# Windowed attention beside routed experts: two key blocks merged into 64 score columns, weights masked after the transpose, and a plain final stage

## The edit

In regular turns the mask product is gone; it is kept, in another form, for the first tile of a sequence. A predicated copy puts the later key block's scores over the earlier block's where the later key is visible, so that each query has 64 score columns, one per key slot. The exponentials and the maxima run over 64 columns, two units of 64 share one transpose, and the transposed weights are multiplied twice by a 0/1 window, once for each set of key rows. The values product runs in array tiles of 64 rows by 32 columns and adds up in PSUM. At the end all 64 turns have the same form, and the combination of the 32 groups follows after them on VectorE alone, with the stores issued from ScalarE's queue.

```diff
 # set-up
-        masks = sb("masks", [P, 2, 2, P], BF16)
+        no_keys = sb("no_keys", [P, 2, P], BF16)
+        later = sb("later", [P, WIN])
+        window = sb("window", [P, 2, 2, WIN])
...
 # TensorE: scores
-                for jj in range(HP):
-                    rows = slice(jj % 2 * WIN, (jj % 2 + 1) * WIN)
-                    MM(S[:, jj, :], twice[rows, :, :].rearrange("p e w -> p (e w)"),
-                       masks[rows, 0 if first else 1, :, :].unsqueeze(2).to_broadcast([WIN, 2, DC, P]), start=True, stop=False)
+                if first:
+                    for jj in range(HP):
+                        rows = slice(jj % 2 * WIN, (jj % 2 + 1) * WIN)
+                        MM(S[:, jj, :], onesb[rows, :], no_keys[rows, :, :].unsqueeze(2).to_broadcast([WIN, 2, DC, P]),
+                           start=True, stop=False)
...
 # VectorE: maxima
-                V.tensor_reduce(nmax[:, :], S[:, :, :].rearrange("p j (u k) -> p (j u) k", k=P), AX.X, ALU.max,
+                dve.sem_inc(s["dve_held"], 1)
+                blocks = S[:, :, :].rearrange("p j (u k) -> p (j u) k", k=P)
+                step(V.copy_predicated(blocks[:, :, 0:WIN], later[:, :].bitcast(I32).unsqueeze(1).to_broadcast([P, NU, WIN]),
+                                       blocks[:, :, WIN:P]), cur[0])
+                V.tensor_reduce(nmax[:, :], blocks[:, :, 0:WIN], AX.X, ALU.max,
                                 negate=True).then_inc(s["max_ready"], 1)
...
 # ScalarE: exponentials
-                    ex = nc.scalar.activation(e_sb[:, u, :], S[:, jj, ag * P:(ag + 1) * P], ACT.Exp,
+                    ex = nc.scalar.activation(e_sb[:, jj * DC + ag % DC, ag // DC, :], S[:, jj, ag * P:ag * P + WIN], ACT.Exp,
...
 # TensorE: transpose_exp
-                for u in range(half * NU // 2, (half + 1) * NU // 2):
-                    last = nc.tensor.transpose(S[:, u // 4, (u % 4) * P:(u % 4 + 1) * P], e_sb[:, u, :], ident[:, :])
+                for n in range(NP // 2):
+                    last = nc.tensor.transpose(S[:, 2 * half, n * P:(n + 1) * P],
+                                               e_sb[:, half * NP // 2 + n, :, :].rearrange("p a k -> p (a k)"), ident[:, :])
...
 # VectorE: weights_low, and weights_high alike
-                V.tensor_copy(pT_sb[:, 0:NU // 2, :].rearrange("p u k -> p (u k)"),
-                              S[:, 0:2, :].rearrange("p b c -> p (b c)")).then_inc(s["pT_low"], 1)
+            def in_window(half):
+                wide = [P, 2, NP // 2, P]
+                return V.tensor_tensor(pT_sb[:, :, half * NP // 2:(half + 1) * NP // 2, :],
+                                       S[:, 2 * half, :].rearrange("p (u c) -> p u c", c=P).unsqueeze(1).to_broadcast(wide),
+                                       window[:, :, :, :].rearrange("p b e w -> p b (e w)").unsqueeze(2).to_broadcast(wide), ALU.mult)
...
 # TensorE: values_product
-            for a in range(2):
-                for g in range(DC):
+                for g in range(DC):
+                    for b in range(2):
                         for jj in range(HP):
-                            ag = a * DC + g
                             cols = slice(g * P + jj * 32, g * P + jj * 32 + 32)
-                            last = MM(M[jj * 32:(jj + 1) * 32, ag * P:(ag + 1) * P], (v0, v1)[a][:, cols],
-                                      pT_sb[:, jj * 4 + ag, :], start=True, stop=True)
+                            for a in range(2):
+                                keys = slice(a * WIN, (a + 1) * WIN)
+                                last = MM(S[jj * 32:(jj + 1) * 32, 2 + a, g * P:(g + 1) * P], (v0, v1)[b][keys, cols],
+                                          pT_sb[keys, b, jj * DC + g, :], start=(b == 0), stop=(b == 1))
...
 # VectorE: the end, in place of the mixed one
+            for g in range(GROUPS):
+                dve.wait_ge(gathered[g % OUT], (g // OUT + 1) * 16)
                 if g >= OUT:
                     dve.wait_ge(stored[g % OUT], (g // OUT) * 16)
                 for n in range(GT):
                     tile = g * GT + n
                     last = V.scalar_tensor_tensor(ost[:, g % OUT, n, :], gath(g)[:, n, 0, :], wtop[:, 0, tile:tile + 1],
                                                   xn_all[:, tile, :], ALU.mult, ALU.add)
+                step(last, cur[0])
+                for n in range(GT):
+                    tile = g * GT + n
+                    last = V.scalar_tensor_tensor(ost[:, g % OUT, n, :], gath(g)[:, n, 1, :], wtop[:, 1, tile:tile + 1],
+                                                  ost[:, g % OUT, n, :], ALU.mult, ALU.add)
                 last.then_inc(s["combined"], 1)
...
 # ScalarE: after its last turn
+            for g in range(GROUPS):
+                act.wait_ge(s["combined"], g + 1)
+                nc.scalar.dma_start(ot[:, g * GT:(g + 1) * GT, :], ost[:, g % OUT]).then_inc(stored[g % OUT], 16)
```

More of the change, by code:

```diff
@@ L76, in attention_and_experts @@
         scratch = sb("scratch", [P, 2 * NU * P + 2 * G4])
[L77 to L78 removed]
+        e_sb = scratch[:, 0:NP * P].rearrange("p (u a k) -> p u a k", a=2, k=WIN)
+        pT_sb = scratch[:, NU * P:2 * NU * P].rearrange("p (b u c) -> p b u c", b=2, c=P)
         raw = sb("raw", [P, 2, 1024])
@@ L231, in w_part @@
             return h2[:, 4 * (k - 2):4 * (k - 1), :].rearrange("p f d -> p (f d)")
[L235 to L239, removed]
         def start(engine, name, by=1):
@@ L304, in _ @@
                 turn(e * UE + (UE - 1), True)
-            with sp.Fori(NT - UE, MIXED) as i:
+            with sp.Fori(NT - UE, NT) as i:
                 load_x(i)
@@ L320, in _ @@
                 gather_rows(g)
[L321 to L329, removed]
+            for g in range(GROUPS):
+                sp.wait_ge(s["combined"], g + 1)
                 if g + OUT < GROUPS:
@@ L363, in numbers @@
                 nc.gpsimd.memset(upper[:, :], 1.0)
-                nc.gpsimd.memset(masks[:, :, :, :], 0.0)
+                nc.gpsimd.memset(later[:, :], 1.0)
+                nc.gpsimd.memset(window[:, :, :, :], 1.0)
+                nc.gpsimd.memset(no_keys[:, :, :], 0.0)
                 step(nc.gpsimd.iota(ends_i[:, 0:NE], pattern=[[-1, NE]], base=NE, channel_multiplier=0))
             def mask_half(h):
[L368 to L375, removed]
+                m = slice(h * WIN, (h + 1) * WIN)
+                step(nc.gpsimd.affine_select(out=later[m, :], in_=later[m, :], pattern=[[-1, WIN]], base=0,
+                                             compare_op=ALU.is_ge, fill=0.0, channel_multiplier=1))
+                step(nc.gpsimd.affine_select(out=window[m, 0, :, :], in_=window[m, 0, :, :], pattern=[[0, 2], [-1, WIN]], base=0,
+                                             compare_op=ALU.is_gt, fill=0.0, channel_multiplier=1))
+                step(nc.gpsimd.affine_select(out=window[m, 1, :, :], in_=window[m, 1, :, :], pattern=[[0, 2], [1, WIN]], base=0,
+                                             compare_op=ALU.is_ge, fill=0.0, channel_multiplier=-1))
             def selectors():
-                for h in range(2):
-                    step(nc.gpsimd.tensor_copy(twice[h * WIN:(h + 1) * WIN, :, :],
-                                               ident[h * WIN:(h + 1) * WIN, h * WIN:(h + 1) * WIN].unsqueeze(1).to_broadcast([WIN, 2, WIN])))
+                nc.gpsimd.memset(no_keys[:, 0, 0:WIN], NEG)
                 nc.gpsimd.affine_select(out=upper[:, :], in_=upper[:, :], pattern=[[1, P]], base=0,
@@ L468, in keys_and_x, with turn @@
                 nc.gpsimd.tensor_tensor(xres[:, :], xres[:, :], bo_b[:, :], ALU.add).then_inc(s["xres_ready"], 1)
-            def turn(i, base):
+            def turn(i, base, ahead=2):
                 steps[0] = 0
@@ L473, in turn @@
                 keys_and_x(i)
-                rms_norm(i + 1, base)
-                stage(i + 2)
+                if ahead >= 1:
+                    rms_norm(i + 1, base)
+                if ahead >= 2:
+                    stage(i + 2)
                 expert_rows(i)
-                wait("gT_ps", i + 2)
-                gather(i + 2, base)
+                if ahead >= 2:
+                    wait("gT_ps", i + 2)
+                    gather(i + 2, base)
             turn(0, base0)
-            with pool.Fori(1, MIXED) as i:
+            with pool.Fori(1, NT - 2) as i:
                 turn(i, base0 + i * 3)
[L483 to L511, removed]
+            base0 += (NT - 2) * 3
+            turn(NT - 2, base0, ahead=1)
+            turn(NT - 1, base0, ahead=0)
         @block.scalar
@@ L609, in attention_hi, with turn @@
                 copy(aTh[:, :, :].rearrange("p c t -> p (c t)"), at[:, :]).then_inc(s["aTh_ready"], 1)
-            def turn(e, i, last):
+            def turn(e, i, last, ahead=1):
                 if last:
@@ L615, in turn @@
                 nc.scalar.activation(warm[:, :], minus_half[:, :], ACT.Exp)
-                rows_hi(i + 1)
+                if ahead:
+                    rows_hi(i + 1)
```

(193 more changed lines are left out.)

19 lines of the change are left out of this document (6 added, 13 removed).

## The program it belongs to

```python
# x: 8 x 1024 x 256;  N = 8192 tokens;  H = 16 heads of 16;  W = 64;  8 experts, top 2
xn = _layernorm(x)
# attention: token `row` sees the 64 keys row-63 .. row
q, k = _rmsnorm(q, qn_w), _rmsnorm(k, kn_w)
scores = einsum('bhqd,bhkd->bhqk', q, k) / sqrt(16)
invalid = (col > row) | (row - col >= W)
scores = where(invalid, -inf, scores)
...                       # a term that is constant along a row and drops out of the softmax
out = softmax(scores) @ v;   attn = out @ wo + bo
# experts: the 16384 (token, expert) pairs sorted by expert, cut into 8 equal chunks
h = gelu(einsum('ecd,edf->ecf', chunks, W1));   eo = einsum('ecf,efd->ecd', h, W2)
ffn = zeros(N, 256).at[rev].add(eo * sw[:, None])
return x + attn + ffn
```

## The kernel as it stood

| what | value |
| --- | --- |
| time, median of 3 | 1568.41 us |
| profiled execution: time, span | 1570.39 us, 1568.7 us |
| mean granted TensorE clock | 0.952 of full |
| busy: PE, DVE, ACT, POOL | 90%, 73%, 68%, 64% |
| one steady turn (start of one row maximum to the next, 697.79 to 718.33) | 20.5 us |
| PE busy from 200 to 1380 us | 1164.3 of 1180 us |
| the 60 regular turns end, the mixed end begins | about 1386 us |
| last expert product ends, first gather of results lands | 1441.2, 1453.4 us |
| the steady turn's 32 score products start | 716.77 us |
| two of VectorE's combining steps, 128x256, the last of the run | 0.87 us |
| DMA in all | 102.71 MB |

### Its profile

The page is one execution under the profiler, slowest core; times in us unless marked ns, Lnnn a source line. Parts: engine busy times, 40 slices in busy tenths (PEclk is TensorE's granted clock), DMA queues, the critical chain, the costliest instruction groups (busy, mean ns, idle before and its releaser), DMA issues.

```text
span 1568.7 us, 39905 instructions
## 1 busy us (share of the span) xinstructions
PE 1418.3 (90%) x14096; PEld 1298.5 (83%) x14096; DVE 1145.4 (73%) x1947; ACT 1068.0 (68%) x3246; POOL 1000.2 (64%) x956
## 2 busy tenths in 40 slices
PE   6758999999999999999999999999999999987443
PEld 5737998899989998899889998999899998986332
DVE  6686777877787778777787778777777787732776
ACT  3646777777777777777777777777777776742543
POOL 6306776676666766666677675766766766642773
PEclk9858999999999999999999999999999999999566
DMA  9501101111111002111110111111100121111666
GB/s 299 198 17 45 34 26 57 55 33 33 60 60 33 26 31 80 33 33 33 60 57 27 33 57 57 33 33 60 60 29 28 30 84 34 34 31 57 203 210 211
DMA packets 68560, 102.71 MB, mean 65 GB/s; under 512 B 7592, under 2 KB 50096, under 8 KB 68528
## 3 DMA queue, kind: packets, MB, share of 16 engines
q1 hardware_dynamic: 56240, 68.72, 13.2%
q0 software_dynamic: 12288, 33.57, 7.0%
HBM read 68.71 MB, written 33.55 MB: 65 GB/s over the span
## 4 chain that ended last, share of the span: by engine, by line
PE 66%; DVE 11%; issue 8%; DMA 5%; POOL 4%; ACT 4%; SPq 1%; DVEq 0%; POOLq 0%; ACTq 0%
PE hidden_ps L1101 18%; PE ffn_ps L1152 18%; PE attn_ps L1001 9%; PE scores_ps L1159 6%; PE attn_ps L1177 3%; DMA xy<-normed_rows,toks 3%; PE scores_ps L1138 3%; ACT scratch L598 2%; DVE nmax L862 2%; PE hidden_ps L1087 2%; DVE raw L958 2%; PE scores_ps L1166 1%; PE scores_ps L1093 1%; PE scores_ps L1131 1%; POOL expert_rows L455 1%
## 5 line engine op out<-in xcount | busy, mean ns | idle before, releaser
L598 ACT ACTIVATE scratch<-scores_ps,nmax 128x128 f32<-128x128 f32 x1024 | 358.2, 404 | 14.2 <-DVE nmax L862 14.1
L420 POOL TENSOR_TENSOR rms<-rms,minus_half 128x32 f32<-128x32 f32 x64 | 349.6, 5463 | 5.4 <-POOL rms L419 0.2
L1101 PE MATMUL hidden_ps<-gTh,w1h 128*128 128x256 f32 x1024 | 309.1, 302 | 1.5 <-issue 1.5
L1152 PE MATMUL ffn_ps<-w2h,hh 128*128 128x256 f32 x1024 | 291.0, 284 | 1.7 <-DVE w2l L784 1.7
L1101 PE MATMUL hidden_ps<-gTl,w1h 128*128 128x256 f32 x1024 | 287.0, 280 | 0.0
L1101 PE MATMUL hidden_ps<-gTh,w1l 128*128 128x256 f32 x1024 | 286.6, 280 | 0.0
L1152 PE MATMUL ffn_ps<-w2h,hl 128*128 128x256 f32 x1024 | 284.9, 278 | 0.0
L1152 PE MATMUL ffn_ps<-w2l,hh 128*128 128x256 f32 x1024 | 284.8, 278 | 0.0
L574 ACT ACTIVATE hf<-hidden_ps 128x512 f32<-128x512 f32 x256 | 152.9, 597 | 155.0 <-PE hidden_ps L1101 148.0
L598 ACT ACTIVATION_READ_ACCUMULATOR scratch<-scores_ps,nmax 128x1 f32 x1024 | 250.9, 245 | 0.0
L1101 PEld LDWEIGHTS hidden_ps<-gTh,w1h 128*128 128x128 f32 x1024 | 193.8, 189 | 13.8 <-issue 13.7
(11 more groups left out here) (183 smaller groups left out, 3258.1 us busy)
## 6 DMA issues: line engine op xcount, KB each, us to landing
raw<-in_L_ffn_W_dram SPq DMA_DIRECT2D x32, 512.0 KB, 4.3
xn_all<-in_L_attn_x_dram SPq DMA_DIRECT2D x16, 512.0 KB, 8.9
normed_rows<-xn_all SPq DMA_DIRECT2D x16, 512.0 KB, 5.3
xres<-in_L_attn_x_dram SPq DMA_DIRECT2D x64, 128.0 KB
side<-expert_rows SPq DMA_DIRECT2D x16, 512.0 KB, 4.5
out_dram<-raw SPq DMA_DIRECT2D x32, 256.0 KB, 2.5
hf<-expert_rows SPq DMA_DIRECT2D x8, 512.0 KB, 4.4
xy<-expert_rows SPq DMA_DIRECT2D x8, 512.0 KB, 4.3
```

What stands on the lines that cost most here:

```text
L420: step(nc.gpsimd.tensor_tensor(rms[:, :], rms[:, :], minus_half[:, :].to_broadcast([P, 2 * H]), ALU.pow), base)
L598: ex = nc.scalar.activation(e_sb[:, u, :], S[:, jj, ag * P:(ag + 1) * P], ACT.Exp, bias=nmax[:, u:u + 1], accum_out=lsum[:, u:u + 1])
L1101: return MM(HB[:, q % 2, (f % 2) * UNIT:(f % 2 + 1) * UNIT], (w1h, w1l, w1h)[k][:, c, f * P:(f + 1) * P], (gTh, gTh, gTl)[k][:, c, :], sta ...
L1152: last = MM(FM[:, n * D:(n + 1) * D], h[:, c, rows], w[:, c, :], start=(c == 0 and k == 0), stop=(c == FCH - 1 and k == 2))
```

## A guess before measuring

TensorE and an equally long path through GpSimd's gather bound steady turns. Plain end: combining from 1467 us, plus 82 for groups and 4 for the last store, 1553; less 15 (62 turns at 0.25) gives 1538 us, range 1513 to 1566.

## Timing with the edit

Change in run time: -2.9%.

The changed kernel takes 1524.24 us (median of 4, 1517.97 to 1529.2) against 1568.26 us: ratio 0.9707, 95% interval 0.9656 to 0.9758, so 44 us or 2.9% faster. The profiled execution took 1517.97 us, its span 1516.2 us, so it stands 6 us under the median; sums from the two traces come to 52 us, not 44. Some 5 of the 52 lie ahead of turn 2, where the executions of all kernels here differ by up to 6 us among themselves (the first row maximum starts between 128.9 and 134.8 us).

The account below looks back on a forecast made before the run.

Parts of the forecast that it names:

- 15 for the end and 15 for the merge: Whole kernel: plain end with combining gives 1553 us; merged attention takes off 15 us more over 62 turns, giving 1538.
- The combining after the last turn: After the turns: 32 groups of 0.79 MB at 2.55 us each, 82 us, plus 4 us for the last store.
- The start of the combining: After the last turn: 1386 us plus 61 for turns 60 to 62, about 14 for the last unit, 6 first gather: near 1467.
- The path of GpSimd's gather as the second limit: Steady turns: a path through GpSimd's squares to the last gather is as long as TensorE's, so about half the saving returns.
- The values product: TensorE, each turn: 32 to 64 matmuls, near 1.08 us if row tiles overlap, doubled if not; +0.5 us taken.
- The wait at VectorE: Each turn: the values product will meet a wait at VectorE, so the net gain of 0.35 us is cut to 0.25.
- The mask products: TensorE, seven turns of eight: removed, saving 0.53 us from their start to the scores' start, 0.61 with the last end.
- Eight transposes less: TensorE, each turn: eight of sixteen transposes removed, saving 1.03 us.
- The maxima: VectorE: one 2.28 us maximum becomes a predicated copy and a maximum, 1.2 us each plus a wait: +0.3 us on GpSimd's path.
- The strongest way to the other side: Copy at twice the cost, row tiles serial: turns +0.4 us, groups 2.7 us, total 1583 us; slower by over 0.5%: 0.11.

## Review

### Why the forecast of 1538 us held, and which of its steps did not

The main cause of the 44 us is the end. With the plain end alone the kernel before went from 1570.7 to 1531.0 us, 39.7 us less; with the merged attention alone it went to 1564.2 us, 6.5 us less. The forecast had split its 30 us as 15 for the end and 15 for the merge: both sizes were wrong, in opposite directions, and that the time came out well inside the range of 1513 to 1566 us is partly luck, as they cancelled.

**The combining after the last turn was put at 2.55 us a group, and took 1.96 us.** This is the term of the sum that failed: 86 us for 32 groups and the last store, where the kernel took 66. The forecast had divided the 210 GB/s of the old end by its DMA busy share of 64%, which gives 328 GB/s, and rounded up for loss. The groups came every 1.96 us (32 in 62.7 us), at 368 GB/s over the last 66 us with a busy share of 1.01. So the busy share did not scale to the full rate: the old end moved fewer bytes for each busy microsecond than the new one. Why is not shown. The Trainium skill, page "DMA: Bandwidth & Descriptors", section "Where 436 GB/s comes from", puts the fabric at 435 GB/s and the HBM side at about 358 GB/s a core, and says that the HBM side binds for transfers between HBM and SBUF; an estimate by that lower number would be 2.2 us a group. This trace, with one core at work, stands above it at 368 GB/s, and the measurement decides.

**The start of the combining came out right.** The forecast had it at 1467 us before its 15 us for the merge were taken off, so at 1452 us with them; it was 1450 us. That agrees in part by luck: 7 us came off between turns 2 and 59 and 5 us ahead of them, and the last tile's attention, with the scatter and the first gathers beside it, took 15 us from its row maximum where the sum had 20.

**Why the plain end is shorter** was not argued in the forecast beyond its sum. With the last expert units, four attention tiles and the groups run one after the other, the kernel took 52 us more than with the units and tiles side by side and the same form of combining: the units took 54 us and the tiles 76 us, where both together took 74 us. A tile alone still took 18 to 20 us, as long as a turn with an expert unit in it, and TensorE was idle for 33 of the 76 us; its granted clock was 0.63 there, and what the clock adds to a tile was not separated. The form of combining was not the reason: put back over three engines, with its stores on SyncE's queue, it cost 5.4 us.

**The path of GpSimd's gather as the second limit: right, but incomplete.** The step said that a second path, from GpSimd's squares of queries and keys to its last gather of input rows, is as long as TensorE's turn, so that what TensorE saves comes back about half, 0.35 us net a turn, cut to 0.25 us. In plain turns 0.6 us came through (20.4 to 19.8 us; with the savings as measured, half would be (1.3 - 0.2)/2 = 0.55 us). They take 19.5 and 20.2 us by turns, and even 19.6 us once the gather is issued earlier, as a delay that acts on the turn after next would have it. But the rule left out the three turns around a weight load. Those grew from 65.3 to 67.3 us, seven times, and ate 14 of the 21 us. TensorE waits there twice for about 2 us for the gathered rows, and behind eight of these fourteen waits its granted clock fell to 0.50, the 1.2 GHz level, for 3.4 us. The three turns together took 64.7 and 65.0 us without a fall, 66.7 and 67.4 with one, 68.8 to 69.4 with two. By these times it is the clock that made them longer than before: about 17 us in all, by an estimate of 2.4 us a triple over the two without a fall.

Issuing the gather ahead of the scatter takes away both, the waits (34.5 us to 0.3 on TensorE) and every fall of the clock before the last turn: 51.7 us less on the changed kernel (1472.6 us), 13.7 us on the kernel before (1557.0 us). With the gather out of the way the merge is worth 42 us from turn 2 to 59, and 7 us without. So the merge did what it was for, and its gain was held back by late gathers and by the clock behind them.

**The values product was charged 0.5 us, and cost 0.08.** 64 matmuls took 1.16 us where 32 took 1.08. The Trainium skill, page "TensorEngine Tiling (Array Packing)", section "Key Properties", says that different tiles can work in parallel. The trace agrees: twice the matmuls, in eight tiles of 64 rows by 32 columns, in 1.16 us. The wait at VectorE that the forecast expected for this product did not appear: it has no idle time ahead of it from 200 to 1380 us. The mask products are gone, 0.53 us as forecast. Eight transposes less were priced at 1.03 us and gave 0.86 us (twice 1.03 before, twice 0.60 after). Of about 1.3 us net, 0.8 us reaches a turn once the gather is out of the way (20.4 to 19.6 us). Where the rest goes was read and not tested: TensorE now waits 0.35 us at the projection for VectorE's low half of x, which the mask products had covered.

**The maxima were charged 0.3 us and cost 0.2.** The predicated copy of 1024 elements in PSUM took 1.22 us, as much as a plain copy of that size from PSUM to SBUF, and the maximum over 1024 also 1.22 us. The strongest way to the other side, a copy at twice that price and matmuls one after the other, did not happen in either part.

### What to carry to other kernels

Before work is cut from the busiest engine of a steady loop, look for a second path that ends at the same point, and follow it into the turns that carry something extra (here weights): the cut is worth only what that path lets through, 7 us here against 42 once a gather was issued one instruction group earlier. Look at the granted clock behind the waits as well: a wait of 2 us cost here about 2 us more where the clock fell behind it. In this kernel attention tiles, a chain across engines, were cheapest beside expert units, up to the last tile; taking them apart for the sake of a mixed end cost 40 us. A stage's DMA rate divided by its busy share is no safe guide to the rate at full load: 328 GB/s by that, 368 measured.

### What the runs showed of the hardware

- Loads of 512 KB and stores of 256 KB on two queues ran at 368 GB/s over 66 us, against 204 GB/s in the end of before, where attention tiles ran between the groups; with both on one queue and three engines between load and store it was 325 GB/s.
- TensorE's granted clock fell to 0.50 for 3.4 us behind eight of fourteen waits of about 2 us, after busy stretches at 1.00; waits as long around the first two weight loads were followed by no fall. With the waits gone no fall was left until the last turn.
- A pair of row gathers issued about together with 1 MB of weights kept TensorE waiting 1.9 us, and a pair that came 2.7 us late on GpSimd's own path 2.0 us.
- Halving an exponential's width from 128 to 64 columns saved little: 16 of them with their sum reads took 4.83 us in a steady turn after, from 709.69 us, where they had taken 5.69 us in one of before, from 700.11 us.

The same exponentials stand in the chains of waits, in the last turn of the kernel after and in the last but one of before, where the chain counts from 0.1 us after the first exponential's start:

```profile
1438.42 4.84 ACT scratch L554 x32
```

```profile
1515.67 5.58 ACT scratch L598 x32
```
